# A state-space scan in chunks: the order of decay, matrix and exponential, and clamps moved to VectorE

## What was changed

On GpSimd a step decays the state of chunk t first and makes the matrix of chunk t+1 after it; the matrix of chunk 1 is made ahead of the loop. On ScalarE a step takes the exponential of chunk t+1 right behind its clamp, ahead of the square of chunk t-1. The clamps of chunks 0 and 1 move from ScalarE to VectorE (subtract, then minimum with 0, so the sign of the exponential's scale changes). The exponential of the cumulated rows (`ecum_exp`) comes ahead of the others, and the row that depends on it is cleared on its own. On TensorE the first transposes wait for two fewer gate blocks, two of the memory's weight products go to other banks, six products of no use are added (`keep_busy(4, 6)`), and the waits for the weights stand after the first `mix`.

```diff
@@ -46,7 +46,7 @@
 )
 ACT_EVENTS = (
     "ln_sd_1", "rms_sd_1", "ln_sd_2", "rms_sd_2", "dt_rows_kept", "dt_e", "a_exp", "dt_ln",
-    "nat_kept", "w_sk_kept", "w_valT_kept", "wend_exp", "dec_exp", "ecum_exp", "w_key_kept", "w_vgate_kept", "w_val_kept",
+    "nat_kept", "ecum_exp", "w_sk_kept", "w_valT_kept", "wend_exp", "dec_exp", "w_key_kept", "w_vgate_kept", "w_val_kept",
     "gn_sd", "bias_ready_1", "bias_ready_2", "pool_rows_1", "pool_rows_2",
     "ln2_sd_1", "ln2_sd_2", "ln3_sd",
 )
@@ -488,15 +488,15 @@
 
             pool.wait_ge(pool_once, at("state_set"))
             make_m(0, 0)
+            make_m(1, 1)
             pool.wait_ge(dve_once, at("first_cleared_2"))
-
-            def step(t, p, first=False):
-
+            decay_state(0)
+
+            def step(t, p):
+
+                decay_state(t)
                 make_m(t + 1, 1 - p)
-                decay_state(t)
-                if not first:
-                    sum_squares(t - 1, 1 - p)
-            step(0, 0, True)
+                sum_squares(t - 1, 1 - p)
             step(1, 1)
             with pool.Fori(1, NT // 2 - 1) as i:
                 step(2 * i, 0)
@@ -687,17 +687,16 @@
                 act.wait_ge(pe_once, at("nat_turned"))
                 act.activation(w_nat[0:SD, :, :].rearrange("p a n -> p (a n)"), in_bank("n", 0)[0:SD, :], ACT.Copy).then_inc(act_once, reached("nat_kept"))
 
-            def clamp(t, p, wait):
+            def clamp(t, p):
                 act.wait_ge(S(f"cum_loaded{p}"), 8 * (t - p) + 16)
-                if wait:
-                    act.wait_ge(S("intra_mm"), t - 1)
+                act.wait_ge(S("intra_mm"), t - 1)
                 for h in range(H):
                     i = act.activation(lmat[:, p, h, :], cum_all[:, p, h, :], ACT.Relu, bias=cum[:, ds(t * H + h, 1)], scale=-1.0)
                 i.then_inc(S("clamped"), 1)
 
-            def decay_matrix(t, p):
+            def decay_matrix(t, p, sign=-1.0):
                 act.wait_ge(S("clamped"), t + 1)
-                act.activation(lmat[:, p, :, :], lmat[:, p, :, :], ACT.Exp, scale=-1.0).then_inc(S("decay_mat"), 1)
+                act.activation(lmat[:, p, :, :], lmat[:, p, :, :], ACT.Exp, scale=sign).then_inc(S("decay_mat"), 1)
 
             row_sd(1, range(0, 4))
             act.wait_ge(S("w_loaded"), 32)
@@ -721,22 +720,19 @@
                     soft_plus()
                 if kind == "n":
                     keep_nat()
-                    act.wait_ge(dve_once, at("cum_kept"))
-                    act.wait_ge(S("conv_sum"), NX * (NBLK - 1))
-                    act.wait_ge(S("past_kept"), NX * (NBLK // 2))
-                    clamp(0, 0, False)
                 if (kind, n) == ("z", NZ * NBLK - 3):
                     silu_conv(PAIRS * NBLK - 2)
             silu_conv(PAIRS * NBLK - 1)
+            act.wait_ge(dve_once, at("wend_diff"))
+            act.activation(ecum_rows, cum_rows, ACT.Exp).then_inc(act_once, reached("ecum_exp"))
             act.wait_ge(pe_once, at("w_sk_mm"))
             act.activation(w_sk[0:SD, :], bank[7][0:SD, 0:D], ACT.Copy).then_inc(act_once, reached("w_sk_kept"))
             act.wait_ge(pe_once, at("w_valT_mm"))
             act.activation(w_valT.rearrange("p k n -> p (k n)"), bank[5][:, :], ACT.Copy).then_inc(act_once, reached("w_valT_kept"))
-            decay_matrix(0, 0)
-            act.wait_ge(dve_once, at("wend_diff"))
+            decay_matrix(0, 0, 1.0)
             act.activation(wend, wend, ACT.Exp).then_inc(act_once, reached("wend_exp"))
             act.activation(dec, dec, ACT.Exp).then_inc(act_once, reached("dec_exp"))
-            act.activation(ecum_rows, cum_rows, ACT.Exp).then_inc(act_once, reached("ecum_exp"))
+
             def square(t, p):
                 act.wait_ge(S("gated_ready"), t + 1)
                 act.activation(sq[:, p, :, :], gated[:, p, :, :], ACT.Square).then_inc(S("sq_ready"), 1)
@@ -755,20 +751,19 @@
                                bias=nrm[:, 2, i], scale=nrm[:, 1, i]).then_inc(S("res_added"), 1)
 
             act.wait_ge(pe_once, at("w_key_mm"))
-            act.activation(w_key.rearrange("p k n -> p (k n)"), bank[6][:, :], ACT.Copy).then_inc(act_once, reached("w_key_kept"))
+            act.activation(w_key.rearrange("p k n -> p (k n)"), bank[3][:, :], ACT.Copy).then_inc(act_once, reached("w_key_kept"))
+            decay_matrix(1, 1, 1.0)
             act.wait_ge(pe_once, at("w_vgate_mm"))
-            act.activation(w_vgate.rearrange("p k n -> p (k n)"), bank[4][:, :], ACT.Copy).then_inc(act_once, reached("w_vgate_kept"))
+            act.activation(w_vgate.rearrange("p k n -> p (k n)"), bank[2][:, :], ACT.Copy).then_inc(act_once, reached("w_vgate_kept"))
             act.wait_ge(pe_once, at("w_val_mm"))
             act.activation(w_val.rearrange("p k n -> p (k n)"), bank[7][:, :], ACT.Copy).then_inc(act_once, reached("w_val_kept"))
-            clamp(1, 1, False)
-            decay_matrix(1, 1)
             act.wait_ge(S("res_cols"), 4)
 
             def act_step(t, p, first=False):
 
-                clamp(t + 1, 1 - p, True)
+                clamp(t + 1, 1 - p)
+                decay_matrix(t + 1, 1 - p)
                 square(t - 1, 1 - p)
-                decay_matrix(t + 1, 1 - p)
                 scale_rows(t - 1)
                 keep_out(t - 1, first)
             act_step(1, 1, True)
@@ -1130,11 +1125,20 @@
             for a in range(2):
                 r = slice(a * HP, (a + 1) * HP)
                 dve.tensor_copy(d_cols[r, :], d_skip[r, :].rearrange("p (k a) -> p k a", a=2)[:, :, a]).then_inc(dve_once, reached(f"d_cols_set_{a + 1}"))
-            dve.wait_ge(S("conv_done"), NX * NBLK)
-
-            def finish_decays():
+            dve.wait_ge(S("conv_sum"), NX * NBLK)
+
+            def clamp(t):
+                dve.wait_ge(S(f"cum_loaded{t}"), 16)
+                for h in range(H):
+                    i = dve.tensor_scalar(lmat[:, t, h, :], cum_all[:, t, h, :], cum[:, t * H + h:t * H + h + 1], 0.0, ALU.subtract, ALU.min)
+                i.then_inc(S("clamped"), 1)
+
+            def clear_first():
                 dve.wait_ge(act_once, at("ecum_exp"))
                 dve.memset(ecum_rows[TB * H:TB * H + H, :], 0.0).then_inc(dve_once, reached("first_cleared_1"))
+
+            def finish_decays():
+                dve.wait_ge(act_once, at("dec_exp"))
                 dve.memset(th(dec)[:, 0:NT:TB, :], 0.0).then_inc(dve_once, reached("first_cleared_2"))
                 dve.tensor_tensor(wend, wend, dt_v, ALU.mult).then_inc(dve_once, reached("decay_ready"))
                 dve.wait_ge(dve_once, at("decay_ready"))
@@ -1151,6 +1155,8 @@
                 xv = bank[0][:, :].rearrange("p (h n) -> p h n", h=H)
                 for dst, col in ((xdt, dt_v), (xend, wend)):
                     if dst is xend and isinstance(t, int) and t == 0:
+                        clear_first()
+                        clamp(1)
                         finish_decays()
                     i = dve.tensor_tensor(dst[:, p, :].rearrange("p (h n) -> p h n", h=H), xv, heads(col[:, ds(t * H, H)], HP), ALU.mult)
                 i.then_inc(S("sides_ready"), 1)
@@ -1185,8 +1191,10 @@
                 dve.wait_ge(S("y_ready"), t + 1)
                 dve.tensor_tensor(gated[:, p, :, :], y_in[:, p, :, :], zsT[:, :, ds(t * P, P)], ALU.mult).then_inc(S("gated_ready"), 1)
 
+            clamp(0)
             chunk_sides(0, 0, False)
             chunk_sides(1, 1, False)
+            dve.wait_ge(S("conv_done"), NX * NBLK)
             sum_y(0, 0, True)
             add_state(0)
             gate(0, 0, False)
@@ -1697,24 +1705,25 @@
                           ).then_inc(S("g_mm"), 1)
 
             pe.wait_ge(S("raw_ready"), NX * NBLK)
-            pe.wait_ge(S("zs_ready"), NZ * NBLK)
-            pe.wait_ge(dve_once, at("tot_kept"))
+            pe.wait_ge(S("zs_ready"), NZ * NBLK - 2)
+            pe.wait_ge(act_once, at("nat_kept"))
             turn(0, 0, False)
 
             summ, q_nat = w_nat[0:SD, 0, :], w_nat[0:SD, 1, :]
-            pe.wait_ge(act_once, at("nat_kept"))
             pe.matmul(bank[7][0:SD, 0:D], mem_k_w[:, :], summ, start=True, stop=True).then_inc(pe_once, reached("w_sk_mm"))
             for k in range(KD):
                 m = pe.matmul(bank[5][:, k * D:(k + 1) * D], mem_v_w[:, k * P:(k + 1) * P], summ, start=True, stop=True)
             m.then_inc(pe_once, reached("w_valT_mm"))
+            pe.wait_ge(S("zs_ready"), NZ * NBLK)
+            keep_busy(4, 6)
             pe.wait_ge(act_once, at("w_sk_kept"))
             for k in range(KD):
-                m = pe.matmul(bank[6][:, k * D:(k + 1) * D], w_sk[0:SD, k * P:(k + 1) * P], q_nat, start=True, stop=True)
+                m = pe.matmul(bank[3][:, k * D:(k + 1) * D], w_sk[0:SD, k * P:(k + 1) * P], q_nat, start=True, stop=True)
             m.then_inc(pe_once, reached("w_key_mm"))
             pe.wait_ge(act_once, at("w_valT_kept"))
             for c in range(KD):
                 for k in range(KD):
```

(6 more changed lines are left out.)

## The program it belongs to

```python
def _mamba2(x, in_w, conv_w, conv_b, dt_bias, A_log, D_param, gnorm_w, out_w):
    zxbcdt = x @ in_w.T                       # z, xBC, dt
    xBC = silu(causal_conv(xBC) + conv_b)     # xs (8 x 64), Bm (128), Cm (128)
    dt = softplus(dt + dt_bias)
    dA = exp(dt * -exp(A_log))
    dtx = dt[..., None] * xs
    def step(h, inp):
        dA_t, dtx_t, B_t, C_t = inp
        h = h * dA_t[:, :, None, None] + dtx_t[..., None] * B_t[:, None, None, :]
        y = einsum('bhpn,bn->bhp', h, C_t)
        return (h, y)
    y = scan(step) + D_param * xs
    y = rmsnorm(y * silu(z), gnorm_w)
    return y @ out_w.T
```

## Baseline

| | before |
|---|---|
| time, median of 3 runs | 683.0 us (681.26 to 684.34) |
| the profiled execution: its own time | 682.72 us |
| the profiled execution: its span | 681.0 us |
| mean granted TensorE clock, share of full | 0.947 |
| busy TensorE (products) | 612.4 us (90%) |
| busy VectorE | 386.7 us (57%) |
| busy ScalarE | 326.3 us (48%) |
| busy GpSimd | 170.9 us (25%) |

### Profiler output for the unedited kernel

The page is one execution under the profiler, slowest core; times in us unless marked ns, Lnnn a source line. Parts: engine busy times, 40 slices in busy tenths (PEclk is TensorE's granted clock), DMA queues, the critical chain, the costliest instruction groups (busy, mean ns, idle before and its releaser), DMA issues.

```text
span 681.0 us, 14066 instructions
## 1 busy us (share of the span) xinstructions
PE 612.4 (90%) x4826; PEld 484.0 (71%) x4827; DVE 386.7 (57%) x945; ACT 326.3 (48%) x709; POOL 170.9 (25%) x190
## 2 busy tenths in 40 slices
PE   7999977878877899998789999998779999999995
PEld 5444446656655756565478888887679999999994
DVE  4977746776666667275445555564454544444431
ACT  3888976666556441225366665555113332322310
POOL 0200014555666330552000000000021223223211
PEclk9999968899889898997699999999779999999998
DMA  8000305444442292000700000000830101101100
GB/s 252 29 0 0 105 4 181 148 132 131 131 139 73 77 399 94 4 0 2 246 10 17 12 16 18 18 17 18 243 114 17 41 31 31 43 25 38 34 16 0
DMA packets 47275, 49.50 MB, mean 73 GB/s; under 512 B 7606, under 2 KB 41626, under 8 KB 47226
## 3 DMA queue, kind: packets, MB, share of 16 engines
q1 hardware_dynamic: 41882, 43.65, 19.7%
q0 software_dynamic: 2208, 5.14, 2.7%
q10 hardware_dynamic: 3136, 0.07, 0.3%
HBM read 39.24 MB, written 5.26 MB: 65 GB/s over the span
## 4 chain that ended last, share of the span: by engine, by line
PE 70%; issue 10%; DVE 9%; ACT 4%; POOL 4%; DVEq 1%; DMA 1%; POOLq 0%; ACTq 0%
PE banks L2152 12%; PE banks L2163 12%; PE banks L1635 10%; PE banks L2008 4%; DVE arena L1179 3%; PE banks L1914 3%; PE banks L2033 2%; PE banks L1669 2%; POOL arena L480 2%; PE banks L1984 2%; PE banks L2038 2%; PE banks L2051 2%; PE banks L2047 2%; DVE ybuf L1394 1%; PE banks L1952 1%
## 5 line engine op out<-in xcount | busy, mean ns | idle before, releaser
L2163 PE MATMUL banks<-arena,prob_b 128*128 x368 | 83.1, 379 | 0.0
L996 ACT ACTIVATE prob_b<-banks,gate_w 128x128 f32<-128x128 f32 x92 | 26.2, 368 | 117.5 <-PE banks L2152 117.5
L2152 PE MATMUL banks<-ybuf 128*128 128x128 f32 x560 | 78.7, 275 | 0.0
L2163 PEld LDWEIGHTS banks<-arena,prob_b 128*128 128x128 f32 x368 | 68.2, 190 | 8.4
L2152 PEld LDWEIGHTS banks<-ybuf 128*128 128x128 f32 x560 | 72.1, 192 | 1.1
L1635 PE MATMUL banks<-featT,ybuf 128*128 128x512 f32 x160 | 70.2, 594 | 1.1 <-ACT featT L647 1.1
L1394 DVE TENSOR_REDUCE ybuf<-banks 128x12 f32<-128x1848 f32 (+1 forms) x32 | 46.2, 1442 | 21.2 <-PE banks L2008 21.2
L1635 PEld LDWEIGHTS banks<-featT,ybuf 128*128 128x128 f32 x160 | 29.8, 190 | 36.6 <-issue 35.0
L1115 DVE SCALAR_TENSOR_TENSOR arena<-arena,conv_w 128x512 f32<-128x512 f32 x72 | 48.9, 746 | 11.5 <-ACT arena L661 11.5
L611 POOL DMA_INDIRECT out<-featT,dts x23 | 23.3, 1013 | 121.5 <-DVE featT L1581 121.5
L471 POOL TENSOR_TENSOR arena<-arena 128x1024 f32<-128x1024 f32 x16 | 37.7, 2358 | 57.7 <-ACT arena L700 57.7
(11 more groups left out here) (347 smaller groups left out, 1275.6 us busy)
## 6 DMA issues: line engine op xcount, KB each, us to landing
arena<-cum_rows SPq DMA_DIRECT2D x16, 512.0 KB, 4.7
arena<-W1T SPq DMA_DIRECT2D x8, 1024.0 KB, 13.3
arena<-W2T SPq DMA_DIRECT2D x8, 1024.0 KB, 11.1
arena<-arena SPq DMA_DIRECT2D x16, 320.0 KB, 3.2
featT<-ecum_rows SPq DMA_DIRECT2D x30, 128.0 KB, 3.0
xres<-x SPq DMA_DIRECT2D x4, 512.0 KB, 10.8
x_rows<-xres SPq DMA_DIRECT2D x16, 128.0 KB, 2.3
ybuf<-attn_in_wT SPq DMA_DIRECT2D x1, 1288.0 KB, 7.1
```

What stands on the lines that cost most here:

```text
L996: i = act.activation(hidT[:, p, f, :], bank[2 * p + 1][:, (f - 4) * P:(f - 3) * P], ACT.Relu, bias=b1_cols[:, ds(e * NFF + f, 1)])
L2152: m = pe.matmul(bank[2 * p + half][:, f * P:(f + 1) * P], w1_now[k][p][:, (4 * half + f) * P:(4 * half + f + 1) * P], xsT[:, p, k, :], sta ...
L2163: m = pe.matmul(bank[4 + p][:, 0:D], hidT[:, p, f, :], w2_of[:, ds(e * NFF + f, 1), :].rearrange("p a n -> p (a n)"), start=(f == 0), stop ...
```

## Expected

The prediction took a loop through four engines, 8.02 us per chunk, to bound the scan, and engines' own work after the cut. From 683 us it took 25 us for the scan and 7 for the earlier start: 651 us, range 641 to 664.

## On the chip

Faster: a run takes 4.5% less time than it did.

The changed kernel takes 651.08 us (median of 4 runs, 650.1 to 653.62) against 682.13 us before (median of 4): a ratio of 0.9549, 95% interval 0.9507 to 0.9591. The span of the profiled executions fell from 681.0 to 648.6 us, by 32.4 us.

A forecast was written before the change was run, and what follows sets the result against it.

The forecast's parts named there:

- the second chunk's products start some 7 us earlier: Ahead of the scan: two clamps leave ScalarE for VectorE, so these products, at 110.24 us before, come some 7 us earlier.
- the change cuts the loop twice: Scan loop: gate leaves it on ScalarE, decay no longer follows GpSimd's 2.36 us product; about 3 us of loop left.
- the engines' own work binds: Scan, loop cut: VectorE's work, TensorE's nearly the same, sets the step, taken as 6.25 us where it was 8.02.
- 5.86 us of VectorE: Scan, per chunk: VectorE without its wait for the decay, 8.02 - 2.16 us.
- 25 were forecast: Scan, second chunk's products to the last: 14 steps, each 1.77 us shorter, 25 us saved.
- what the forecast added to it: Scan step: allowance from 5.86 to 6.25 us for VectorE and TensorE meeting each other and the DMA queue.
- The way to the other side: Scan gate: VectorE and GpSimd disturb each other in SBUF, 9.01 us a step, 697 us; chance of slower 0.02.

## Afterwards

### Why the forecast of 651 us came out, and which of its steps did not

The main cause of the gain is the one that the forecast named. Before, a step of 7.97 us was a loop through four engines: square, exponential, matrix product, decay, state addition, gate. The change cut it by the order of work on two engines: the exponential ahead of the square on ScalarE, and the decay ahead of the matrix product on GpSimd. With these two orders put back as before, and all else of the change left in, the kernel took 675.1 us and a step 7.97 us again. So the orders are worth 24 of the 31 us (675.1 to 651.08), and the rest of the change, which moves the start of the scan, the other 7. Put back one at a time, ScalarE's order cost 15.3 us and GpSimd's 8.2 us, so neither alone gives the gain. TensorE's clock is not behind the shorter step: before, one step had a granted clock of 0.79 and the next 1.00, and both took 8.02 us.

Step by step:

- That the second chunk's products start some 7 us earlier was right. They start at 102.67 in place of 110.24 us, 7.6 us earlier, in the changed kernel and in the one with both orders put back. That the clamps are the reason was only argued, and that stays open: no run undid them without the rest. The forecast had no term for TensorE's clock, which before was granted at 0.50 to 0.52 from 91 to 100 us, where TensorE's products stood in the chain, and in the changed kernel at 1.00 in this whole stretch; nor had it one for the added and moved products on TensorE.
- That the change cuts the loop twice, once on GpSimd and once on ScalarE, was right for GpSimd's order in the way that it was told. With the matrix put ahead of the decay again the step is 6.83 us, the kernel 659.3 us, and the chain runs through mask, matrix product and decay. The gate is still in that loop, by way of VectorE's mask, though ScalarE's cut was to take it out. For ScalarE's order the reason held only as long as GpSimd's order is as before: there the exponential ahead of the square alone took the step from 7.97 to 6.83 us. With GpSimd's new order in place it was wrong. With the square ahead of the exponential again the kernel takes 666.4 us, but not because data is late: the state addition waits for nothing. The late exponential makes GpSimd's sums and decay late, and these then fall into VectorE's gate, whose four operations take 3.06 us. With the sum of y in PSUM, where the gate is not slowed, the same order took 640.57 against 639.19 us, no more than the runs scatter.
- That then the engines' own work binds, 5.86 us of VectorE, so 6.25 us a step: this is the step that failed. The step is 6.38 us, and the scan gave 22.3 us where 25 were forecast. What binds is neither VectorE's own work nor TensorE's, and what the forecast added to it, 0.39 us for the two meeting each other and the DMA queue, had the wrong neighbour: in ten steps VectorE waited 2.4 us, all for its own gate. It is VectorE and GpSimd that take turns. The gate's operations read two tensors from SBUF, and beside GpSimd's work on SBUF they, or it, take longer: the gated product took 1.57 us beside a decay and 0.69 us ahead of one, and the decay then 1.59 in place of 1.04 us. With the sum of y read from PSUM instead, the same operations took 1.12 and 0.69 us beside a running GpSimd, the step fell to 5.58 us and the kernel to 639.19 us. Without the turns the kernel is thus 12 us faster than the changed one, and then TensorE's products, 5.64 us end to end, set the step.
- The 5.86 us were not VectorE's own work either. It was busy for 5.5 us of a step before, and part of that was time lost beside GpSimd: the gate's four operations took 1.34 us in the steps of the kernel before, with GpSimd's sums beside them, and 1.13 us where GpSimd was idle.
- The way to the other side that the forecast named, VectorE and GpSimd disturbing each other in SBUF, is what happened, in smaller size. It had 3.15 us a step for it; the changed kernel loses 0.8 us to it against the kernel whose sum of y lies in PSUM, and TensorE takes over there.

The sum agrees with the time to 0.1 us partly by luck. The scan gave 2.7 us less than forecast, the start 0.6 us more, and 2.6 us came from the 459 us behind the scan, where nothing was changed. These are terms of the two profiled executions, whose spans differ by 32.4 us; the medians differ by 31.05. In the traces of the eight kernels this last stretch lasts between 455.3 and 460.8 us, without a pattern that follows the change. It goes with TensorE's granted clock there: 455.3 us at 0.97, 456.6 to 458.5 at 0.96, 458.7 to 460.8 at 0.95. What moves the clock no run shows, and the 2.6 us are not put down to the change.

The Trainium skill tells of these turns on its page "SBUF — State Buffer", section "Who interferes with whom": a VectorE instruction with two SBUF inputs contends with a GpSimd instruction that reads SBUF, and which of the two is blocked is decided by which was issued first. The traces agree on both: 1.57 against 0.69 us for the gated product, 1.04 against 1.59 us for the decay. The same section says that an instruction with at most one SBUF input, outside the faster modes with two ports, does not contend; the state addition, which reads the state from SBUF and its increment from PSUM, took 0.68 or 0.69 us throughout, beside a running GpSimd too, which agrees.

### What to carry to other kernels

An engine that is busy all the time need not be working all the time: compare the duration of the same operation beside a busy neighbour and beside an idle one before its busy time is taken as the floor of a step. When a loop between engines is cut, ask what will newly run at once; here VectorE's operations on two SBUF tensors and GpSimd's work took turns. The sum of y kept in PSUM, where TensorE had written its part, ended these turns at no cost in the operations' own time (1.12 and 0.69 us): the kernel went from 651.08 to 639.19 us, and ScalarE's order, worth 15.3 us without it, no longer mattered.

### What the runs showed of the hardware that had not been expected

Holding one engine back from a collision can move the collision and gain nothing: with the decay made to wait for the gated product, that product fell from 1131 to 693 ns, the four operations ahead of it rose from 460 to 538 ns, and the kernel took 651.15 in place of 651.08 us. A VectorE clamp with one SBUF tensor and a scalar per partition was blocked too: eight of them took 1.89 us where GpSimd made no product and 3.75 us across a GpSimd product of 2.38 us, and the longest single clamp took 2.38 us against a median of 0.28. Why the clamp is slowed and the state addition, which also reads one tensor from SBUF, is not, no run here shows.
